# Attention output added to x by VectorE out of PSUM, with the engines' lists placed anew

**Profiler page.** How to read it: one execution, slowest core, us unless ns; L and a number is a source line. 1 busy time by engine, 2 the same in 40 slices (tenths; PEclk the granted TensorE clock), 3 DMA queues, 4 the chain that set the end, 5 groups by cost and what they waited for, 6 DMA issues and landing times.

```text
span 496.4 us, 7099 instructions
## 1 busy us (share of the span) xinstructions
PE 429.8 (87%) x2152; PEld 311.5 (63%) x2152; DVE 340.4 (69%) x851; ACT 369.8 (74%) x663; POOL 170.0 (34%) x233
## 2 busy tenths in 40 slices
PE   5597797869998798999989999999999878999266
PEld 2395674646776576667667665777676656797034
DVE  2335977975799973999999998987434671223941
ACT  5979779996977759699649875757997789546434
POOL 1060763484267871267940260163100002000000
PEclk9869989998999899999999999999999999999869
DMA  7838795006800128400058200000001000000000
GB/s 191 287 104 220 230 364 128 3 8 170 216 15 1 29 58 210 114 0 1 2 135 207 68 1 22 0 2 1 1 0 23 0 1 1 22 0 2 0 0 21
DMA packets 34340, 35.46 MB, mean 71 GB/s; under 512 B 12792, under 2 KB 30336, under 8 KB 34048
## 3 DMA queue, kind: packets, MB, share of 16 engines
q1 hardware_dynamic: 34016, 30.84, 23.6%
q10 hardware_dynamic: 288, 4.19, 2.2%
HBM read 13.78 MB, written 1.05 MB: 30 GB/s over the span
## 4 chain that ended last, share of the span: by engine, by line
PE 56%; ACT 14%; DVE 13%; issue 7%; SPq 3%; POOL 3%; DMA 2%; DVEq 0%; POOLq 0%; ACTq 0%
PE psF L844 16%; PE psS L859 15%; PE psB L800 3%; SPq L601 3%; PE psM L907 2%; PE psM L899 2%; DMA wrep<-XX 2%; PE psM L677 2%; ACT L1417 2%; ACT L1419 2%; DVE zb L2146 2%; ACT hid L1613 2%; DVE XX L2182 1%; PE psB L687 1%; DVE norm L2173 1%
## 5 line engine op out<-in xcount | busy, mean ns | idle before, releaser
L859 PEld LDWEIGHTS psS<-we2s,hid 128*128 128x128 f32 x1024 | 129.7, 193 | 33.1 <-issue 27.1
L844 PE MATMUL psF<-h,we1s 128*128 128x256 f32 (+1 forms) x384 | 136.5, 465 | 8.0 <-ACT hid L1613 6.0
L1613 ACT ACTIVATE hid<-psF,col 128x256 f32<-128x256 f32 (+1 forms) x192 | 99.7, 542 | 53.2 <-PE psF L844 49.7
L859 PE MATMUL psS<-we2s,hid 128*128 128x128 f32 x1024 | 131.3, 276 | 5.8 <-DVE acc L2231 5.7
L844 PEld LDWEIGHTS psF<-h,we1s 128*128 128x128 f32 x384 | 66.6, 195 | 39.0 <-issue 17.5
L3249 POOL TENSOR_TENSOR QS<-H,qn 128x256 f32<-128x256 f32 x64 | 57.7, 909 | 86.9 <-DVE H L2217 84.2
L2231 DVE SCALAR_TENSOR_TENSOR acc<-psS,gate,acc 128x128 f32<-128x128 f32 x128 | 41.5, 342 | 46.4 <-PE psS L859 46.3
L2217 DVE TENSOR_TENSOR_SCAN H<-A,psT 128x320 f32<-128x320 f32 x64 | 52.2, 816 | 1.3
L1419 ACT ACT_TABLE_LOAD x39 | 50.0, 1283 | 1.4 <-PEq L3544 0.7
L2196 DVE TENSOR_TENSOR psT<-wrep,H 128x360 f32<-128x360 f32 x64 | 40.0, 626 | 13.8 <-DMA wrep<-XX 12.1
L3283 POOL TENSOR_TENSOR x<-x,gdb 128x512 f32<-128x512 f32 (+1 forms) x5 | 4.4, 871 | 131.7 <-PE psM L677 131.5
(11 more groups left out here) (254 smaller groups left out, 659.1 us busy)
## 6 DMA issues: line engine op xcount, KB each, us to landing
wrep<-XX SPq DMA_DIRECT2D x72, 160.0 KB, 3.3
krep<-kn SPq DMA_DIRECT2D x64, 128.0 KB, 2.5
hid<-fold_mats_dram SPq DMA_DIRECT2D x22, 256.0 KB, 3.7
we1s<-we_dram ACTq DMA_DIRECT2D x1, 2048.0 KB, 9.0
we2s<-we_dram ACTq DMA_DIRECT2D x1, 2048.0 KB, 15.7
outT_dram<-x SPq DMA_DIRECT2D x3, 256.0 KB, 3.7
M<-mats_dram SPq DMA_DIRECT2D x1, 576.0 KB, 5.4
x<-xT_dram SPq DMA_DIRECT2D x2, 256.0 KB, 7.1
```

Of the source, the lines that this page charges most:

```text
L844: mm(bank[name][:, 0:(b - a) * TWS[w]], we1s[:, e, k * P:(k + 1) * P], h2[w % 2][:, a * TWS[w]:b * TWS[w]], start=True, stop=True).then_in ...
L859: last = mm(bank[name][:, t * P:(t + 1) * P], hid[n % 2][:, k, t * P:(t + 1) * P], we2s[:, e, k, :], start=(k == 0), stop=(k == HT - 1))
L1613: nc.scalar.activation(hid[x_ % 2][:, k, 0:c], psF[n % 2][:, 0:c], ACT.Silu, bias=pc("be1", HT * e + k)).then_inc(s_hid_done, 1)
```

**Starting point.**

- Time, median of 3 runs: 498.4 us (497.78 to 500.36)
- The profiled execution: its time, its span: 498.22 us, 496.4 us
- PE busy: 429.8 us (87%), 2152 matmuls
- ACT busy: 369.8 us (74%)
- DVE busy: 340.4 us (69%)
- POOL busy: 170.0 us (34%)
- Chain that ended last: PE, ACT, DVE, issue: 56%, 14%, 13%, 7%

**Computes.**

```python
mod = (_silu(L0_c) @ L0_wmod).reshape(L0_c.shape[0], 6, 1, -1)
sa, ca, ga, sb, cb, gb = (mod[:, 0], mod[:, 1], ...)
ga = (2 * (ga >= 0) - 1) * jnp.maximum(jnp.abs(ga), 0.25)
h = _layernorm(x, axis=-1) * (1 + ca) + sa
# _L0_attn_ref: a scan over tokens, then O @ Wo.T + bo
x = x + ga * _L0_attn_ref(h, ...)
h = _layernorm(x, axis=-1) * (1 + cb) + sb
x = x + gb * _L0_ffn_ref(h, ...)      # y = xt + mixture of experts
```

**Change tried.** For each of the eight halves the ACT eviction and the two POOL operations are left out. DVE takes the PSUM bank directly: eight operations on 128 x 32 elements, one for each batch, `x = ps * ga + x`. The bias is added apart: DVE makes `gob = ga * bo` once (128 x 8), and POOL adds `gob` to x of each half (128 x 256) once the front LayerNorm has read it. `read["B"]`, the release of the bank, goes from the ACT eviction to the add. Three semaphores are merged into others. The lists of PE, ACT, DVE and POOL are in a new order throughout, with seven fills before and seven after, at other places; on DVE `clear()`, a set of memsets, comes ahead of `begin()`.

```diff
+DIRECT = [0, 1, 2, 3, 4, 5, 6, 7]
...
+        gob = sb("gob", P, NB)
...
-                read["B"] = s_ao_done, h + 1
+                read["B"] = (s_x1_done, h + 1) if h in DIRECT else (s_ao_done, h + 1 - sum(i < h for i in DIRECT))
...
 # DVE
             def out_bias():
                 dve.wait_ge(s_mod_done, 1)
+                v_.tensor_tensor(gob[:, :], mod[:, GA, :], pc("bo").broadcast_to([P, NB]), ALU.mult).then_inc(s_gdb_done, 1)
...
+            def attn_residual(h):
+
+                w = [w for w in range(W) if h in halves(w)][0]
+                at = (h - T0[w] // HALF) * HC
+                ps = bt(psB[:, at:at + HC])
+                x_ = x[:, :, h * HALF:(h + 1) * HALF]
+                dve.wait_ge(s_attn_mm, h + 1)
+                dve.wait_ge(s_bo_done, 1 + DIRECT.index(h))
+                if h > 0:
+                    dve.wait_ge(s_x1_done, h)
+                for b in range(NB):
+                    last = v_.scalar_tensor_tensor(x_[:, b, :], ps[:, b, :], mod[:, GA, b:b + 1], x_[:, b, :], ALU.mult, ALU.add)
+                last.then_inc(s_x1_done, 1)
...
 # POOL
+            def attn_bias(h):
+
+                w = [w for w in range(W) if h in halves(w)][0]
+                x_ = x[:, :, h * HALF:(h + 1) * HALF]
+                pool.wait_ge(s_gdb_done, 1)
+                pool.wait_ge(s_ln_c, LN["front", w] + 1)
+                g_.tensor_tensor(x_, x_, gob[:, :].unsqueeze(2).broadcast_to([P, NB, HALF]), ALU.add).then_inc(s_bo_done, 1)
...
 # PE's list, around the first output
+            project(2, 3)
             attn_out(0)
-            project(2, 3)
             project(2, 4)
-            fill(23)
             center(("moe", 0))
             variance(("moe", 0))
...
 # DVE's list, around the first output
+            solve_product(1, 2)
             tap(2, 1, 0)
-            solve_product(1, 2)
             tap(2, 1, 1)
+            attn_residual(0)
             solve_rest(1, 2)
             tap(2, 1, 2)
-            for i in range(0, 3):
-                tap(2, 2, i)
+            tap(2, 2, 0)
+            tap(2, 2, 1)
+            ln(("moe", 0))
+            tap(2, 2, 2)
             for i in range(0, 3):
                 tap(2, 3, i)
-            ln(("moe", 0))
             chunk_seed(1, 0)
...
 # ACT's list: attn_branch(0) to attn_branch(7) are gone
-            attn_branch(0)
...
 # POOL's list: attn_gate and attn_residual are gone, attn_bias comes in
-            attn_gate(0)
-            attn_residual(0)
...
+            attn_bias(0)
...
```

More of the change, by code:

```diff
@@ L918, in _ @@
             first_modulation()
-            fill(32)
+            fill(54)
             center(("front", 1))
-            for i in range(0, 4):
+            for i in range(0, 3):
                 project(0, i)
             variance(("front", 1))
+            fill(38)
+            project(0, 3)
             project(0, 4)
+            fill(61)
             square_sums(0, 0)
@@ L973, in _ @@
             first(0, 0, 3)
-            first(0, 1, 0)
+            for i in range(0, 4):
+                first(0, 1, i)
             second(0, 0, 0)
-            first(0, 1, 1)
             second(0, 0, 1)
-            first(0, 1, 2)
+            first(0, 2, 0)
             gate_rows(0)
-            first(0, 1, 3)
-            first(0, 2, 0)
             first(0, 2, 1)
+            first(0, 2, 2)
             router_bias(0)
-            first(0, 2, 2)
             first(0, 2, 3)
@@ L989, in _ @@
             second(0, 1, 1)
-            first(0, 3, 0)
             square_sums(2, 1)
             second(0, 2, 0)
-            fill(35)
+            first(0, 3, 0)
             second(0, 2, 1)
@@ L998, in _ @@
             first(0, 3, 3)
+            first(0, 4, 0)
             key_products(2, 0)
+            first(0, 4, 1)
             key_products(2, 1)
-            second(0, 3, 0)
-            first(0, 4, 0)
-            first(0, 4, 1)
             project(3, 1)
@@ L1033, in _ @@
-            project(3, 4)
-            for i in range(0, 4):
-                first(1, 0, i)
+            first(1, 0, 2)
+            first(1, 0, 3)
             second(0, 7, 0)
             second(0, 7, 1)
+            first(1, 1, 0)
+            center(("front", 4))
+            first(1, 1, 1)
             second(1, 0, 0)
-            first(1, 1, 0)
             second(1, 0, 1)
-            first(1, 1, 1)
             first(1, 1, 2)
-            center(("front", 4))
             first(1, 1, 3)
@@ L1045, in _ @@
             first(1, 2, 0)
+            experts_back(0)
+            first(1, 2, 1)
             gate_rows(1)
-            first(1, 2, 1)
+            second(1, 1, 0)
             first(1, 2, 2)
-            second(1, 1, 0)
+            first(1, 2, 3)
+            second(1, 1, 1)
+            first(1, 3, 0)
             router_bias(1)
[L1051 to L1054, removed]
             first(1, 3, 1)
+            first(1, 3, 2)
@@ L1056, in _ @@
             attn_out(2)
+            first(1, 3, 3)
             variance(("front", 4))
             square_sums(3, 0)
-            fill(37)
             square_sums(3, 1)
             second(1, 2, 0)
-            first(1, 3, 2)
-            first(1, 3, 3)
             second(1, 2, 1)
-            first(1, 4, 0)
-            first(1, 4, 1)
             second(1, 3, 0)
-            first(1, 4, 2)
+            for i in range(0, 3):
+                first(1, 4, i)
+            second(1, 3, 1)
             first(1, 4, 3)
-            second(1, 3, 1)
@@ L1111, in _ @@
             first(2, 1, 2)
+            project(4, 3)
+            project(4, 4)
             first(2, 1, 3)
+            first(2, 2, 0)
             second(2, 0, 2)
-            first(2, 2, 0)
+            second(2, 0, 3)
+            second(2, 1, 0)
+            gate_rows(2)
             experts_back(1)
[L1116 to L1120, removed]
-            center(("ssd", 0))
-            router_bias(2)
@@ L1123, in _ @@
[L1123 to L1126, removed]
+            second(2, 1, 1)
+            router_bias(2)
+            for i in range(1, 4):
+                first(2, 2, i)
+            center(("ssd", 0))
             second(2, 1, 2)
             second(2, 1, 3)
+            variance(("ssd", 0))
+            first(2, 3, 0)
             first(2, 3, 1)
+            second(2, 2, 0)
             square_sums(4, 0)
-            second(2, 2, 0)
@@ L1132, in _ @@
             square_sums(4, 1)
+            second(2, 2, 1)
             attn_out(4)
+            second(2, 2, 2)
             first(2, 3, 2)
-            second(2, 2, 1)
             first(2, 3, 3)
-            second(2, 2, 2)
             second(2, 2, 3)
+            first(2, 4, 0)
             second(2, 3, 0)
-            first(2, 4, 0)
+            second(2, 3, 1)
             first(2, 4, 1)
-            ssd_steps(0)
+            second(2, 3, 2)
+            first(2, 4, 2)
+            first(2, 4, 3)
@@ L1143, in _ @@
             ssd_in(0)
[L1144 to L1148, removed]
             second(2, 3, 3)
             first(2, 5, 0)
+            first(2, 5, 1)
+            ssd_steps(0)
+            key_products(4, 0)
+            second(2, 4, 0)
             key_products(4, 1)
-            first(2, 5, 1)
-            second(2, 4, 0)
-            second(2, 4, 1)
             first(2, 5, 2)
             first(2, 5, 3)
-            second(2, 4, 2)
+            for i in range(1, 4):
+                second(2, 4, i)
@@ L1158, in _ @@
             first(2, 6, 0)
-            second(2, 4, 3)
+            first(2, 6, 1)
             attn_out(5)
-            first(2, 6, 1)
+            second(2, 5, 0)
+            first(2, 6, 2)
+            first(2, 6, 3)
             center(("moe", 3))
-            first(2, 6, 2)
+            second(2, 5, 1)
             variance(("moe", 3))
[L1165 to L1168, removed]
+            second(2, 5, 2)
@@ L1169, in _ @@
             first(2, 7, 0)
+            second(2, 5, 3)
             first(2, 7, 1)
-            second(2, 6, 0)
+            for i in range(0, 3):
+                second(2, 6, i)
             router(3)
-            for i in range(1, 4):
-                second(2, 6, i)
+            second(2, 6, 3)
             ssd_out(0)
@@ L1181, in _ @@
             center(("ffn", 0))
+            first(3, 0, 2)
             second(2, 7, 0)
             variance(("ffn", 0))
-            first(3, 0, 2)
             first(3, 0, 3)
@@ L1230, in _ @@
             second(3, 3, 2)
+            first(3, 5, 0)
             second(3, 3, 3)
-            first(3, 5, 0)
             first(3, 5, 1)
-            attn_out(7)
             second(3, 4, 0)
             first(3, 5, 2)
-            for i in range(1, 4):
-                second(3, 4, i)
+            second(3, 4, 1)
+            attn_out(7)
+            second(3, 4, 2)
+            second(3, 4, 3)
             first(3, 5, 3)
@@ L1244, in _ @@
             variance(("moe", 4))
-            for i in range(1, 4):
-                second(3, 5, i)
+            second(3, 5, 1)
             first(3, 6, 2)
```

(337 more changed lines are left out.)

715 lines of the change are left out of this document (332 added, 383 removed).

**Predicted.** Where the change acts, PE and DVE were taken to bound the kernel by turns. 498.4 us plus 2 us for the adds minus 4.5 us of gains gave 495.9 us, with a range of 491 to 501.5 us.

**After the run.** Change in run time: +1.2%.

The changed kernel is slower. It took 504.62 us (median of 4 runs, 503.52 to 504.71) against 498.09 us before (median of 4), a ratio of 1.0121 with a 95% interval of 1.0081 to 1.0161. The profiled execution has a span of 501.7 us, 5.3 us more than before. The granted clock doesn't part them: it was 0.959 in the profiled execution of each.

The account below looks back on a forecast made before the run.

Parts of the forecast that it names:

- What bounds the kernel there: Where the change acts, PE and DVE bound by turns; from 200 to 240 us busy 39.66 and 38.97 of 40 us.
- The cost of an add: On DVE, eight operations a half at 0.244 us each, 1.95 us together; DVE gains 15.6 us in all.
- The 2 us charged for the adds: Four halves fall where DVE is almost full, up to 2 us each; with PE's matmul work unchanged, 2 us charged.
- strongest rival: Adds delay chunk steps where DVE is full: four halves charged whole, 3 us gained, about 503 us; slower by over 0.5%: 0.23.
- The gains, 4.5 us: Savings set against the charge: 1.5 us at the first output, 1.5 us from 160 to 200 us, 1.5 us from new lists.
- The first 1.5 us: At the first output's handoff and its taps, 1.5 us saved; the wait between output and LayerNorm shortens by about 1 us.
- A freer POOL: From 160 to 200 us, 1.5 us of PE's idle 5.4 us comes back, as POOL is freer there.
- The 1.5 us from the new lists: At the start and around the other layer norms, new lists may recover 1.5 us; an estimate with no row.
- ACT and POOL relieved for nothing: Over the kernel, ACT loses 3.8 us and POOL about 8 us of work, neither of which fills a bounding stretch.

**Why the prediction was wrong.**

The main cause of the loss is the time that the eight adds take on DVE, from 120 to 280 us, where DVE is almost full and PE waits for its results (4.1 us before, 11.1 us after). With one addition of 0.42 us, which leaves the gate out, in place of the eight of 1.36 us the kernel took 499.3 us instead of 504.6. With that short addition and idle work behind it that filled DVE up again, by up to 2.2 us more than the adds, it took 504.7 us. With the short addition in halves 1 to 5 alone, the five of that stretch, it took 499.8 us.

**What bounds the kernel there.** The prediction said that two engines bound the kernel by turns, and read PE and DVE as busy for 39.66 and 38.97 of 40 us from 200 to 240 us. That was right, and these numbers already said that DVE had no room. It counted four halves there; five fall between 120 and 280 us, and together they carry the loss.

**The cost of an add.** It put a half at eight times 0.244 us, 1.95 us. It measured 1.36 us, since each of the eight starts 0.16 us after the one before and not 0.244. The eight together are 10.8 us and not 15.6, and DVE as a whole got 11.2 us busier. This term was too large and hid how wrong the next one was.

**The 2 us charged for the adds, as PE's matmul work is unchanged.** This step failed. Unchanged work on PE bounds the time only where PE never waits. Between 120 and 280 us DVE's added time sent results late to PE, and PE's busy time there fell from 150.9 to 145.2 us. Taking the adds out of the new lists and putting eviction and gate back gave 4.0 us, shortening them 5.4 us, each good to about 2 us; the sum had 2 us. In halves 1 to 5 the short addition took 4.7 us off DVE (five times 0.94) and 4.8 us off the time, so there, within that noise, an add's time was paid whole. The prediction's own strongest rival, with four halves charged whole and 3 us of gains, came to 503 us. Even that was 1.6 us under the measured time.

**The gains, 4.5 us.** This step failed as well, and in the sum it weighs more: with 4.0 to 5.4 us for the adds and these gains the sum would have been 497.9 to 499.3 us, still within the predicted range. None of the gains showed. The first 1.5 us were for the handoff at the first output. It did get shorter, by 1.3 us where about 1 us was forecast (from 3.0 to 1.7 us), but it bought nothing: up to 120 us the changed kernel ran 420 matmuls against 423, and the work that PE had left was the same (339.2 and 339.4 us). A freer POOL was to give 1.5 us from 160 to 200 us, but PE was busy for 33.42 us there against 34.65 before, so its idle time grew. POOL's own waits weren't what held PE: with POOL's 5.1 us standstill removed the kernel took 505.3 us. The 1.5 us from the new lists had no row. With the old eviction and gate put back in them they ran at 500.7 us, 2.1 us over before, so no gain of theirs showed.

**ACT and POOL relieved for nothing.** The change takes eight evictions of 0.47 us from ACT, but the new list has two more table loads of 1.28 us, and ACT's busy time barely fell (369.8 to 369.5 us), where the prediction had 3.8 us less. For POOL it had about 8 us, though its own prices give 10.3 us (8 times the sum 1.14 + 1.05 - 0.9); POOL is 13.7 us less busy (170.0 to 156.3). That neither would shorten the time by itself agrees with the rows: from 120 to 280 us PE waited for ACT 3.1 us before and 3.0 us after, and for POOL 1.7 us before. The lists do matter for the adds: with the same adds in the lists of before the kernel took 507.4 us, 8.8 us over before. There PE waited 6.9 us for DVE and 7.0 us for ACT from 120 to 280 us, and DVE stood 3.8 us behind an expert matmul. The new order takes part of that back, and part isn't enough.

**What stays open.** The 2.1 us that the new lists cost with the old branch in them may belong to the order itself or to where the steps were put back. Which of the moved steps help the adds wasn't tried one by one. The kernel with the old branch in the new lists, and the one with the short addition, also differ from before in more than one thing, so the 4.0 to 5.4 us are as near as these runs come to the price of the adds.

The Trainium skill's page "Perfetto Trace Analysis", section "Optimization Strategy", says that a kernel can have several regimes and that the most contended engine changes between them. The traces here agree: 5.9 us more on DVE from 280 to 360 us left PE at 80.0 of 80 us, and 3.4 us more from 120 to 280 us came with 5.7 us less of PE.

**What to carry to other kernels.**

Before work is moved off a lightly loaded engine, look at the receiving engine in the stretch where the work lands, not at its share of the span: DVE's 69% of the span was 89% from 120 to 280 us (142.7 of 160) and 97% from 200 to 240 us. Where it is full, charge the moved time whole, unless a trace shows that the other bound engine never waits for it. A shorter dependence is worth only the idle time that it ends; here 1.3 us less at the first output bought nothing. And to part "the engine is held" from "the result is late", release early and fill the time with idle work, and check in the trace that the idle work takes as long as what it stands for.

**What the runs showed of the hardware.**

Eight DVE operations of 128x32 elements took 1.36 us together, though one shows 243 ns; one of 128x256 took 0.42 us. So eight small ones cost 3.2 times one large one for the same elements. The Trainium skill's page "VectorE: DVE Perf Modes", section "The TRN2 errata — SBUF-src ops pay a fixed extra latency per instruction", has it for operations that read SBUF that the fixed cost lies between instructions, so that many small tiles pay it each time. The ratio of 3.2 agrees in direction. But the operations here read PSUM as well as SBUF, and the forms differ, as the large one leaves out the gate.

Some DVE operations took much longer than their form does elsewhere when POOL was at work. The first step of a chunk, with two SBUF inputs of 360 elements, took 0.54 us alone and 1.05 us at 156.65 us, where POOL ran from 156.60 to 158.65 us:

```profile
156.65 1.05 DVE L2178 TENSOR_TENSOR psT<-wrep,H 128x360 f32<-128x360 f32 x1
...
161.01 0.54 DVE L2178 TENSOR_TENSOR psT<-wrep,H 128x360 f32<-128x360 f32 x1
```

Its mean rose from 626 to 676 ns with the change, 3.3 us over 64 chunks, although POOL had less to do. The Trainium skill's "GPSIMD Engine Reference", section "Key points", says that GpSimd shares its SBUF interfaces with VectorE and contends with instructions of two SBUF inputs, and these rows agree. It isn't the main cause of the measured loss: with the short addition in place of the eight adds the mean was 676 ns too, and the kernel took 499.3 us. How much of the rest it carries wasn't separated.
